# Three steps of an attention loop change place: a context cast, the high part of one tile, and the operations on v

## The chip, the cores and the metric

The kernel runs on one core of a Trainium2 chip. TensorE, VectorE, ScalarE and GpSimd compute; SyncE (SP) only issues DMAs. Each engine works through its own list of instructions in order, and the lists meet at semaphores. The metric is the device time of one execution in microseconds (us), as the median of several runs.

## The reference

Three residual blocks follow each other on x (4 batches of 64 tokens, 256 wide), each on its own layer normalisation of x:

```python
x = x + xattn(layernorm(x), ctx_512)      # 16 heads of 64; 1024 keys of width 128 in each batch
x = x + bank(layernorm(x))                # gelu(scores / norm * sqrt(2048)) over 2048 fixed keys k, times v
x = x + ffn(layernorm(x))                 # 8 experts, each takes its 17 best tokens of a batch
```

The change lies in the first block, and in work for the second that runs beside it. In the first block q = layernorm(x) Wq, keys and values are context times Wk and Wv, then softmax(q k / 8) v, and the projection with Wo and bo. In the second, k and v are inputs of 2048 x 256.

## The kernel before, in words

**The tiles.** Wk is folded into the queries, so that a score is query times context. The block is cut into 32 tiles: four batches b, and eight tiles of 128 rows (two heads by 64 tokens) in each. Tile g has scores of 128 x 1024 in PSUM. For each tile TensorE forms the scores (L522, matmuls on L535), VectorE takes the row maximum (L1132) and turns it into a bias (L1134), ScalarE computes the exp into one of three `probs` buffers (L860), the probabilities are transposed, and six steps later (`LAG`) TensorE multiplies them by the context (L571).

**High and low parts.** Precise float32 products are made from float16: a value is split into a high part (its cast to float16) and a low part (the rest). Contexts, probabilities, k and v are all split so. A context is cast by ScalarE (`context_hi`, L811, cast on L813), its low part is a subtraction on GpSimd (`context_lo`, L375, L377), and then SP issues one DMA that transposes both parts (`turn_context`, L319, L323). Batch b's first tile (g = 8b) waits for that DMA on TensorE.

**Two ways to transpose.** The tiles in `dma_tiles` (19 of the 32; tiles 0, 1, 2, 4, 5, 7, 8, ... 26) are transposed by DMA. Their high part goes into one of four staging slots by ScalarE (`staged_hi`, L841, cast on L845), the low part by GpSimd (`staged_lo`, L400, L407), and SP issues the DMA (L327). GpSimd makes tile 0's high part itself (L404). The other tiles (3, 6, 9, ... and 27 to 31) are turned by TensorE (L477), with copies on ScalarE (L810) and subtractions on VectorE (L996). Four pieces of k go through the same staging (`k_at`).

**The order.** It is written out by hand: each engine has a loop over the tiles or steps g (GpSimd L419, SP L328, TensorE L719, ScalarE L846, VectorE L1125), and the tables `ctx_at`, `k_at` and `v_ops` say at which g an extra piece is put into them. `ctx_at` places contexts 1, 2 and 3 at g = 3, 9 and 18, on ScalarE, GpSimd and SP alike. On SP the load of context 3 follows at g = 3. `v_ops` places twelve operations on v in GpSimd's loop, at the odd g from 3 to 25, behind whatever else stands at that g: for each of four pieces a scaling (L414), a cast (L416) and a subtraction (L418). The last subtraction completes the v split, for which TensorE's second block and SP's load of w1 into v's region wait.

**Waits that matter here.** The scores of tile g need the exp of tile g - 2, as there are two score buffers. The exp of tile g needs the low part of tile g - 3, as there are three `probs` buffers. On VectorE, the reciprocal of four tiles' row sums (L1148) stands at g = 5, 9, ...; TensorE spreads it over the partitions one step later (`spread_recip`, L543, L556). At g = 27 GpSimd computes a power (L366) for the normalisation of x1's first half; VectorE's normalisation (L1014) waits for it, TensorE transposes the result (L608), ScalarE casts it (L836) and VectorE subtracts (L996, into `wk_sb`), all within the loop. The spreading at step 30 waits for that subtraction. In the third block GpSimd scales b2 (L462) while VectorE subtracts low parts of w1 (L994).

Of the kernel before, what the change touches and what calls it, by code (L numbers as in the profile page):

```python
# [8 lines left out]
ALU = mybir.AluOpType  # L9
# [14 lines left out]
def perceiver_kernel(nc, x, ctx_in, wq, wk, wv, wo, bo, bank_k, bank_v, router_w, w1, b1, w2, b2, out):  # L24
# [22 lines left out]
    with ExitStack() as stack:  # L47
        def sb(name, shape, dt=F32):
            return stack.enter_context(nc.sbuf_tensor(name, shape, dt))
        def sem(name):  # L50
            return stack.enter_context(nc.semaphore(name))
# [72 lines left out]
        probs = region_p[:, :].rearrange("p (n k) -> p n k", n=3)  # L124
# [57 lines left out]
        w1_lo = sem("w1_lo")  # L182
        first_scaled, first_split = sem("first_scaled"), sem("first_split")
        v_lo = sem("v_lo")
        part_hi, part_lo = sem("part_hi"), sem("part_lo")
        part_turned = [sem(f"part_turned{n}") for n in range(STAGES)]
        ctx_turned = [sem(f"ctx{b}_turned") for b in range(B)]
        nmax_ok = sem("nmax_ok")
# [58 lines left out]
        STEPS = TILES + 2  # L247
        ctx_at = {3: 1, 9: 2, 18: 3}
        k_at = {12: 0, 15: 1, 21: 2, 24: 3}
        POOL_HI = 1  # L250
        staged_items = []
        for g in range(TILES):
            staged_items += [("p", g)] if g in dma_tiles else []
            staged_items += [("k", k_at[g])] if g in k_at else []
        item_no = {key: n for n, key in enumerate(staged_items)}
        def slot(key):
            return item_no[key] % STAGES
        def turned_count(key):
            return 16 * (item_no[key] // STAGES + 1)
        v_ops = {3 + 2 * n: n for n in range(12)}  # L260
        def place(h):
            m, r = divmod(h, 2)
            return 2 * (4 * (m // 4) + 2 * (m // 2 % 2) + r) + m % 2
# [94 lines left out]
        def _(pool):  # L358
            steps = 0
            def link(ins):  # L360
                nonlocal steps
                steps += 1
                ins.then_inc(pool_step, 1)
                pool.wait_ge(pool_step, steps)
# [33 lines left out]
                link(pool.tensor_copy(ident16[:, :], ident[:, :]))  # L398
                pool.sem_inc(consts, 1)
            def staged_lo(key, src):  # L400
                n = item_no[key]
                if n < POOL_HI:
                    pool.wait_ge(exped, key[1] + 1)
                    link(pool.tensor_copy(staged[:, slot(key), 0], src))  # L404
                else:
                    pool.wait_ge(part_hi, n - POOL_HI + 1)
                pool.tensor_tensor(staged[:, slot(key), 1], src, staged[:, slot(key), 0], ALU.subtract).then_inc(part_lo, 1)  # L407
            def value_op(n):
                piece, op = divmod(n, 3)
# [34 lines left out]
            n = 2  # L444
# [362 lines left out]
        def _(act):  # L807
# [38 lines left out]
            for g in range(STEPS):  # L846
# [6 lines left out]
                if g < TILES:  # L853
                    act.wait_ge(maxed, g + 1)
                    if g >= 3:
                        if g - 3 in dma_tiles:
                            act.wait_ge(part_lo, item_no["p", g - 3] + 1)
                        else:
                            act.wait_ge(turned, first_unit(g - 3) + 2)
                    act.activation(probs[:, g % 3, :], score_ps(g), ACT.Exp, bias=nbias[:, g:g + 1],  # L860
                                   accum_out=den[:, g:g + 1]).then_inc(exped, 1)
                if g == 0:
                    qk_hi_part(2)
                    qk_hi_part(3)
                if g in (2, 3):
                    qk_hi_part(2 * g)
                    qk_hi_part(2 * g + 1)
                if g in dma_tiles and g >= POOL_HI:
                    act.wait_ge(exped, g + 1)
                    staged_hi(("p", g), probs[:, g % 3])  # L870
                if g >= 6 and (g - 6) % GT == 0:
                    recip_copy((g - 6) // GT)
                if g in ctx_at:
                    context_hi(ctx_at[g])
                if g in k_at:
                    n = k_at[g]
# [108 lines left out]
        def _(dve):  # L985
# [47 lines left out]
            def query_copy(n):  # L1033
                dve.wait_ge(q_ps, n + 1)
                dve.tensor_copy(qhT[:, 2 * n:2 * n + 2, :], bank(1, MISC if n == 2 else PV)).then_inc(q_dve, 1)
# [89 lines left out]
            for g in range(STEPS):  # L1125
# [16 lines left out]
                    qk_lo_part(n + 1)  # L1142
                if g in (1, 3):
                    query_copy((g + 3) // 2)
                if g >= 5 and (g - 5) % GT == 0:
                    k = (g - 5) // GT
                    dve.wait_ge(exped, GT * k + GT)
                    dve.reciprocal(rden[:, GT * k:GT * k + GT], den[:, GT * k:GT * k + GT]).then_inc(recip, 1)  # L1148
# [104 lines left out]
```

## Time and profile before

| what | us |
|---|---|
| median of 3 runs (228.55, 228.65, 232.82) | 228.65 |
| the profiled execution | 228.53 |
| its span | 226.7 |

| engine | busy us in the span | share |
|---|---|---|
| TensorE, matmuls (PE) | 207.9 | 92% |
| ScalarE (ACT) | 143.0 | 63% |
| VectorE (DVE) | 128.1 | 56% |
| GpSimd (POOL) | 126.7 | 56% |

The span is the stretch of the profile; the execution's own time is 1.83 us more. Times in the rows are counted from the span's start. The attention loop takes the stretch up to about 124 us, the bank block follows, and the experts begin at about 175 us. A row of the timeline gives start, duration, engine, line, operation and tiles, and in brackets the idle time ahead of it with what ended it.

### The profile page before, as it was taken

To read this page: it belongs to the slowest core of one execution; us is meant where nothing else is said; L and a number is where in the kernel's file an instruction comes from. 1 tells how busy PE (TensorE), PEld (TensorE's weight loads), DVE (VectorE), ACT (ScalarE), POOL (GpSimd) and SP (SyncE) were. 2 spreads that over 40 slices of the span, in tenths; PEclk is the share of its full clock that TensorE was granted. 3 is DMA by queue.
4 is the path that set the end of the run, shared out by engine and by line. 5 is a ranking of instruction groups with operands and counts; after the bars stand their busy time and mean duration, and the time that the engine had idled before them with its cause. 6 is when DMAs were issued, how large, how long until landed. Compare 5 with 4: busy or idle time off the path is not lost.

```text
span 226.7 us, 5280 instructions
## 1 busy us (share of the span) xinstructions
PE 207.9 (92%) x2159; PEld 157.4 (69%) x2159; DVE 128.1 (56%) x239; ACT 143.0 (63%) x245; POOL 126.7 (56%) x97
## 2 busy tenths in 40 slices
PE   0799989999999999999999999996976998999992
PEld 0666547877777877887789598853865776777750
DVE  2258876656657664536776116358368755666302
ACT  2267789888978979547667675188465854552210
POOL 2028569999999999996429960006300694111111
PEclk9999999999999999999999999998899699999999
DMA  6999999999999798795599999800400079762001
GB/s 183 336 407 425 321 203 233 171 160 134 203 169 199 145 199 164 134 197 95 95 313 382 246 194 320 292 26 1 185 3 0 6 279 320 257 192 72 3 0 46
DMA packets 68208, 41.44 MB, mean 183 GB/s; under 512 B 54604, under 2 KB 64532, under 8 KB 67860
## 3 DMA queue, kind: packets, MB, share of 16 engines
q1 hardware_dynamic: 68184, 41.10, 72.4%
q8 instruction: 17, 0.28, 0.5%
q14 instruction: 7, 0.06, 0.1%
HBM read 27.21 MB, written 0.26 MB: 121 GB/s over the span
## 4 chain that ended last, share of the span: by engine, by line
PE 68%; issue 16%; POOL 7%; DVE 4%; ACT 3%; POOLq 0%; DVEq 0%; ACTq 0%
PE ps L571 19%; PE ps L535 18%; PE ps L477 5%; POOL region_p L462 5%; PE ps L621 5%; PE ps L636 5%; PE ps L496 4%; PE ps L600 3%; POOL region_t L467 2%; PE ps L502 2%; PE ps L589 2%; PE ps L556 2%; PE ps L629 2%; DVE region_t L996 1%; DVE region L1055 1%
## 5 line engine op out<-in xcount | busy, mean ns | idle before, releaser
L1132 DVE TENSOR_REDUCE nmax<-ps 128x1 f32<-128x1024 f32 x32 | 39.1, 1223 | 25.9 <-PE ps L535 25.9
L571 PE MATMUL ps<-region_t,region_c 128*128 128x128 f16 x768 | 47.6, 219 | 0.0
L535 PE MATMUL ps<-region_x,region_q 128*128 128x512 f16 x192 | 46.5, 379 | 1.0 <-ACT region_p L860 1.0
L571 PEld LDWEIGHTS ps<-region_t,region_c 128*128 128x128 f16 x768 | 45.3, 98 | 3.0
L860 ACT ACTIVATE region_p<-ps,nbias 128x1024 f32<-128x1024 f32 x32 | 35.8, 1119 | 14.2 <-DVE nbias L1134 14.2
L407 POOL TENSOR_TENSOR region<-region_p,region 128x1024 f16<-128x1024 f32 x19 | 40.3, 2132 | 5.3 <-ACT region L845 4.8
L535 PEld LDWEIGHTS ps<-region_x,region_q 128*128 128x128 f16 x192 | 17.5, 98 | 18.0 <-issue 1.9
L996 DVE TENSOR_TENSOR region_t<-ps,region_t 128x512 f16<-128x512 f32 x34 | 22.1, 686 | 10.3 <-ACT region_t L900 5.4
L467 POOL TENSOR_TENSOR region_t<-region_t 68x256 f16<-68x256 f32 x8 | 5.3, 668 | 29.1 <-ACT region_t L935 29.1
L845 ACT CAST region<-region_p 128x1024 f16<-128x1024 f32 x18 | 18.8, 1046 | 0.5
L810 ACT CAST region_t<-ps 128x512 f16<-128x512 f32 x26 | 13.9, 588 | 6.9 <-PE ps L477 6.8
L366 POOL TENSOR_TENSOR rstd<-vare,mhalf 128x1 f32<-128x1 f32 (+1 forms) x5 | 2.9, 588 | 26.4 <-DVE vare L1008 26.4
L462 POOL TENSOR_SCALAR region_p<-region_p,slot_prob 68x256 f32<-68x256 f32 x8 | 10.8, 1362 | 9.0 <-DVE slot_prob L1210 9.0
L477 PEld LDWEIGHTS ps<-ident,region_p 128*128 128x128 f32 x104 | 12.0, 140 | 2.4
L477 PE MATMUL ps<-ident,region_p 128*128 128x128 f32 x104 | 13.6, 274 | 0.0
L978 ACT CAST region<-ps 68x256 f16<-68x256 f32 x8 | 2.9, 363 | 16.1 <-PE ps L716 16.1
L636 PE MATMUL ps<-region_v,region_t 128*128 128x256 f16 x96 | 12.3, 285 | 0.6 <-DVE region_t L996 0.5
L377 POOL TENSOR_TENSOR region_c<-ctx_in,region_c 128x1024 f16<-128x1024 f32 x4 | 8.5, 2128 | 6.3 <-ACT region_c L813 6.3
L1199 DVE SCALAR_TENSOR_TENSOR region_t<-ps,b1T 128x272 f32<-128x272 f32 x16 | 7.1, 442 | 8.1 <-PE ps L681 8.1
L636 PEld LDWEIGHTS ps<-region_v,region_t 128*128 128x128 f16 x96 | 9.6, 102 | 2.8 <-issue 0.9
L1221 DVE SCALAR_TENSOR_TENSOR region_t<-ps,slot_prob,region_p 68x256 f32<-68x256 f32 x8 | 3.8, 480 | 13.6 <-PE ps L708 13.6
L414 POOL TENSOR_SCALAR region_k<-region_k 128x1024 f32<-128x1024 f32 x4 | 11.1, 2769 | 0.0
(162 smaller groups left out, 378.3 us busy)
## 6 DMA issues: line engine op xcount, KB each, us to landing
region<-in_L_ffn_w_dram SPq DMA_DIRECT2D x4, 1024.0 KB, 6.8
region_k<-in_L_ffn_w_dram SPq DMA_DIRECT2D x4, 1024.0 KB, 8.5
region_q<-in_L_ffn_w_dram SPq DMA_DIRECT2D x4, 1024.0 KB, 10.8
region_c<-in_L_ffn_w_dram SPq DMA_DIRECT2D x4, 1024.0 KB, 7.3
ctx_in<-in_ctx_dram SPq DMA_DIRECT2D x4, 512.0 KB, 7.6
region_k<-in_L_attn_v_dram SPq DMA_DIRECT2D x1, 2048.0 KB, 16.1
region<-in_L_attn_k_dram SPq DMA_DIRECT2D x1, 2048.0 KB, 18.8
region_a<-in_L_xattn_Wq_dram SPq DMA_DIRECT2D x2, 512.0 KB, 5.7
```

The costliest lines, as they stand in the source:

```text
L407: pool.tensor_tensor(staged[:, slot(key), 1], src, staged[:, slot(key), 0], ALU.subtract).then_inc(part_lo, 1)
L462: pool.tensor_scalar(b2_bc[:, e, :], b2_bc[:, e, :], slot_prob[:, e:e + 1], None, ALU.mult).then_inc(b2_scaled, 1)
L477: mm = pe.transpose(dst, src, idn)
L535: mm = pe.matmul(score_ps(g)[:, half * BANK:(half + 1) * BANK], qt[:, qw, b, 2 * t:2 * t + 2, :], ctxT[:, b % 2, cw, half * BANK:(half + 1 ...
L571: mm = pe.matmul(bank(1, PV)[:, q * P:(q + 1) * P], ctx_sb[:, b, cw, c], pT[:, g % TURNED, pw, c, :], start=(c == 0 and cw + pw == 0), sto ...
L621: mm = pe.matmul(bank(j, n), xT_split[:, xw, c, j * P:(j + 1) * P], kT[:, n, kw, c, :], start=(c == 0 and xw + kw == 0), stop=(c == DC - 1 ...
L636: mm = pe.matmul(bank(j, 0)[:, 0:D], actT[:, aw, j, i, :], v_split[:, vw, i * D:(i + 1) * D], start=(i == 0 and aw + vw == 0), stop=(i == ...
L810: act.copy(dst, bank(1, u % 2)).then_inc(turn_act, 1)
L845: act.copy(staged[:, slot(key), 0], src).then_inc(part_hi, 1)
L860: act.activation(probs[:, g % 3, :], score_ps(g), ACT.Exp, bias=nbias[:, g:g + 1], accum_out=den[:, g:g + 1]).then_inc(exped, 1)
L996: return dve.tensor_tensor(dst, src, hi, ALU.subtract)
L1132: dve.tensor_reduce(nmax[:, g:g + 1], score_ps(g), AX.X, ALU.max, negate=True).then_inc(nmax_ok, 1)
```

## The change

In neutral words: (1) ScalarE casts context 1 after the exp of tile 4 and no longer after the exp of tile 3. GpSimd and SP keep their places for that context (g = 3) and wait there. (2) The high part of tile 4 is made by VectorE, at g = 5 behind the row maximum and ahead of the reciprocal, as the larger of the probabilities and themselves, written as float16. GpSimd waits for it on a new semaphore; ScalarE has no step for tile 4. (3) Each of the twelve operations on v comes one g later: 4, 6, ... 26.

```diff
-        POOL_HI = 1
+        hi_by_pool, hi_by_dve = ("p", 0), ("p", 4)
+        act_items = [key for key in staged_items if key not in (hi_by_pool, hi_by_dve)]
-        v_ops = {3 + 2 * n: n for n in range(12)}
+        v_ops = {4 + 2 * n: n for n in range(12)}
             def staged_lo(key, src):
-                n = item_no[key]
-                if n < POOL_HI:
+                if key == hi_by_pool:
                     pool.wait_ge(exped, key[1] + 1)
                     link(pool.tensor_copy(staged[:, slot(key), 0], src))
+                elif key == hi_by_dve:
+                    pool.wait_ge(part_hi_dve, 1)
                 else:
-                    pool.wait_ge(part_hi, n - POOL_HI + 1)
+                    pool.wait_ge(part_hi, act_items.index(key) + 1)
                 pool.tensor_tensor(staged[:, slot(key), 1], src, staged[:, slot(key), 0], ALU.subtract).then_inc(part_lo, 1)
 ...  (ScalarE's loop)
+                if g == 4:
+                    context_hi(1)
-                if g in dma_tiles and g >= POOL_HI:
+                if ("p", g) in act_items:
                     act.wait_ge(exped, g + 1)
                     staged_hi(("p", g), probs[:, g % 3])
-                if g in ctx_at:
+                if g in ctx_at and g != 3:
                     context_hi(ctx_at[g])
 ...  (VectorE's loop)
+                if g == 5:
+                    dve.wait_ge(exped, 5)
+                    dve.tensor_tensor(staged[:, slot(hi_by_dve), 0], probs[:, 4 % 3, :], probs[:, 4 % 3, :],
+                                      ALU.max).then_inc(part_hi_dve, 1)
                 if g >= 5 and (g - 5) % GT == 0:
                     k = (g - 5) // GT
                     dve.wait_ge(exped, GT * k + GT)
```

## Rows read from the trace of the kernel before

**Rows 1.** Busy time by stretch: PE, PEld, DVE, ACT, POOL, granted clock, DMA share, GB/s.
```profile
33.20:153.80 120.60, 120.58 (x1270) 94.33 (x1271) 68.52 (x125) 89.50 (x147) 90.98 (x60) 1.00 0.91 193
```

**Rows 2.** Chain of waits from 31 to 33 us: start, duration, what.
```profile
31.04 0.93 ACT region_c L813
31.97 1.12 ACT region_p L860 x2
33.08 0.14 issue
```

**Rows 3.** Timeline from 32 to 43 us: the steps that the front of the loop rests on.
```profile
32.05 2.12 POOL L377 TENSOR_TENSOR region_c<-ctx_in,region_c 128x1024 f16<-128x1024 f32 x1 [1.97 <-ACT region_c L813]
...
33.11 0.17 DVE L1148 RECIPROCAL rden<-den 128x4 f32<-128x4 f32 x1
...
33.22 1.46 PE L535 MATMUL ps<-region_x,region_q 128*128 128x512 f16 x6 [1.02 <-ACT region_p L860]
...
34.20 2.27 SPq L323 DMA_TRANSPOSE region_x<-region_c  x1
...
34.51 0.60 PE L556 MATMUL ps<-ident,rden 128*128 128x128 f32 x4
...
37.00 4.22 POOL L407 TENSOR_TENSOR region<-region_p,region 128x1024 f16<-128x1024 f32 x2
...
39.01 1.46 PE L535 MATMUL ps<-region_x,region_q 128*128 128x512 f16 x6
...
42.46 1.13 ACT L860 ACTIVATE region_p<-ps,nbias 128x1024 f32<-128x1024 f32 x1
```

**Rows 4.** Line 994, two operands from SBUF: min/median/max ns, first and last start.
```profile
L994 DVE SCALAR_TENSOR_TENSOR region_x<-region_q,region_x x2: 1215/1217/1219, 185.4 to 186.5; 128x1024 f16<-128x1024 f32 x2
```

**Rows 5.** Line 462 as a whole, and timeline rows where it meets line 994.
```profile
L462 POOL TENSOR_SCALAR region_p<-region_p,slot_prob x8: 917/920/2891, 177.7 to 185.6; 68x256 f32<-68x256 f32 x8
...
177.68 1.83 POOL L462 TENSOR_SCALAR region_p<-region_p,slot_prob 68x256 f32<-68x256 f32 x2 [8.96 <-DVE slot_prob L1210]
178.87 1.27 DVE L994 SCALAR_TENSOR_TENSOR region_v<-region_c,region_v 128x1024 f16<-128x1024 f32 x1
...
185.55 2.89 POOL L462 TENSOR_SCALAR region_p<-region_p,slot_prob 68x256 f32<-68x256 f32 x1
185.39 2.35 DVE L994 SCALAR_TENSOR_TENSOR region_x<-region_q,region_x 128x1024 f16<-128x1024 f32 x2
```

**Rows 6.** The context's transposing DMA: landing from 30 to 45 us, and all three.
```profile
DMA to landing us min/median/max: 4.3/4.3/4.3
...
DMA to landing us min/median/max: 4.3/4.4/6.8
```

**Rows 7.** Timeline of GpSimd, tiles 25 to 27.
```profile
100.44 2.13 POOL L418 TENSOR_TENSOR region_v<-region_k,region_v 128x1024 f16<-128x1024 f32 x1
104.57 2.13 POOL L407 TENSOR_TENSOR region<-region_p,region 128x1024 f16<-128x1024 f32 x1 [2.00 <-ACT region L845]
106.66 0.57 POOL L366 TENSOR_TENSOR rstd<-vare,mhalf 128x1 f32<-128x1 f32 x1
```

**Rows 8.** Timeline from 107 to 115 us: what follows the power, in order of time.
```profile
107.26 0.47 DVE L1014 TENSOR_SCALAR xn<-x,mv,rstd 128x256 f32<-128x256 f32 x1 [1.22 <-POOL rstd L366]
...
109.08 1.11 ACT L860 ACTIVATE region_p<-ps,nbias 128x1024 f32<-128x1024 f32 x1 [1.80 <-DVE nbias L1134]
...
110.39 1.07 ACT L810 CAST region_t<-ps 128x512 f16<-128x512 f32 x2
...
111.35 1.13 ACT L860 ACTIVATE region_p<-ps,nbias 128x1024 f32<-128x1024 f32 x1
...
112.46 0.38 ACT L836 CAST wk_sb<-ps 128x256 f16<-128x256 f32 x1
...
112.87 0.42 DVE L996 TENSOR_TENSOR wk_sb<-ps,wk_sb 128x256 f16<-128x256 f32 x1 [0.29 <-ACT wk_sb L836]
...
114.31 0.60 PE L556 MATMUL ps<-ident,rden 128*128 128x128 f32 x4
```

More of the change, by code:

```diff
@@ L184, in perceiver_kernel @@
         v_lo = sem("v_lo")
-        part_hi, part_lo = sem("part_hi"), sem("part_lo")
+        part_hi, part_hi_dve, part_lo = sem("part_hi"), sem("part_hi_dve"), sem("part_lo")
         part_turned = [sem(f"part_turned{n}") for n in range(STAGES)]
```

## The prediction

> **What bounds the kernel now.** I read the busy time by stretch first, because a share over the whole span mixes stages. From 33.2 to 153.8 us TensorE is busy 120.58 of 120.60 us at granted clock 1.00, which is the 2.4 GHz level [rows 1]: there any delay or gain of TensorE goes straight into the time, and nothing else does. So the questions are where TensorE stops just before that stretch, and which new wait the change puts into it. The chain of waits answers the first [rows 2]: ScalarE casts the second context (0.93 us of the chain), then runs the exp of tile 4 (1.12), and 0.14 later TensorE starts the scores of tile 6. The timeline shows that start at 33.22 with 1.02 us of idle time ahead of it [rows 3]. That idle time is what the change can win at most, 0.4% of the span. In the same rows I then looked at what the moved steps feed: GpSimd's low part of the context (32.05 to 34.17), its transposing DMA on SP's queue (34.20), and TensorE's first use of that context, the scores of tile 8 (39.01). Last I followed GpSimd's queue to its end, since all twelve operations on v move on it.
>
> **The front: ScalarE.** The cast and the exp change places. The exp runs 31.04 to 32.16, and its release reaches TensorE 0.14 later, at 32.30 instead of 33.22: 0.92 of the 1.02 us goes. The cast then ends at 33.09 instead of 31.97. ScalarE also loses the cast of tile 4; that alone saves nothing, as TensorE is the one that is full behind it.
>
> **The front: VectorE.** The new max reads two SBUF operands of 1024 float32 columns. The nearest row is the two-operand subtraction from SBUF with the same shape and types, 1217 ns [rows 4]; I take 1.22. It stands where the reciprocal of tiles 0 to 3 stood, at 33.11 [rows 3], with its exp done by then. It ends at 34.33 and the reciprocal at about 34.45. Behind the reciprocal waits TensorE's spreading of it, which started at 34.51; it now starts at 34.57 or so. TensorE thus finishes the scores of tile 6 at 33.6 and idles for almost a microsecond before the reciprocal arrives. **The whole win is given back here: the front term is +0.06, not -0.92.** The split of tile 3 and the row maximum of tile 6, next on VectorE, end no later than before.
>
> **The front: GpSimd and SP.** GpSimd started the context's low part 0.08 after the cast (31.97 to 32.05), so now at 33.17, and reads SBUF while VectorE's max, begun at 33.11, reads two SBUF operands. The trace before has such a meeting in the expert stage [rows 5]: GpSimd's scaling of b2 takes 920 ns, but the one begun at 185.55, 0.16 after a pair of two-operand VectorE subtractions (185.39 to 187.74), took 2.89 and ended at 188.44, 0.70 after the pair. It was held until VectorE was done and then needed 0.22 less than its full time. So I take GpSimd as held until 34.33; the low part (2.12) ends at 34.33 + 2.12 - 0.22 = 36.23. The bounds are no hold at all (33.17 + 2.12 = 35.29) and the other order (below).
>
> SP issues the context's transposing DMA 0.03 after the low part and it lands 4.3 us after the issue; the three such transfers of the run took 4.3 to 6.8 [rows 6]. Before, it landed at 38.5, just half a microsecond ahead of tile 8's scores at 39.01. Now: 36.23 + 0.03 + 4.3 = 40.56, and the scores start at about 40.6. **Term: +1.6 us.** It swallows the 0.06 above, being later on the same engine. With no hold it would be 39.62 and +0.65; with 6.8 us to land, +4.1.
>
> The load of the fourth context and the transpose of tile 4 stand behind that DMA on SP. The load is wanted at tile 18, the transpose at step 10; both have several tiles of room. On GpSimd tile 4's low part now comes ahead of the first v operation, tile 5's behind it: its end moves by as much as the context's (34.17 to 36.23), from 41.22 [rows 3] to about 43.3. The exp of tile 8 waits for that one; it started at 42.46 and is itself moved to about 44.1 by the 1.6 above, so it hides there with some 0.8 to spare.
>
> **The back: twelve operations on v.** Each is unchanged in work; one tile later swaps it with the low parts beside it, which come forward by its length, and an exp waits for the low part of three tiles before. The last is different [rows 7]. Before, the last subtraction (2.13) ran at 100.44 in front of tile 26's low part, and GpSimd then idled 2.00 us until ScalarE's cast for it. Now it comes after that low part, and the idle time stays unused. Queued behind it is the power for x1's first half (106.66), which so starts 2.09 later, at 108.75 (in the time of before; the front shift moves all of this alike). VectorE's normalisation waits for that power: 107.26 had ended 1.22 us of waiting [rows 8], so it becomes 109.35. Behind it on VectorE stands the row maximum of tile 28, hence the exp of tile 28: 109.08 becomes 111.17 to 112.28 (the scores of tile 30, at 112.14 before, wait 0.3 for it). From there ScalarE runs without a gap: the copies of tile 27 (1.07) to 113.35, the exp of tile 29 from 113.24 (0.11 before the copies end, as before), the cast of x1's transpose 1.11 after that at 114.35 (0.38), VectorE's subtraction 0.03 later at 114.76 (0.42), ending 115.18. TensorE's spreading of the seventh group's reciprocals needs this; 0.14 later is 115.32 against 114.31. **Term: +1.0 us.** So 1.1 of the 2.1 us hide under TensorE's own queue. The bounds are 0 (some step has room that I don't see) and 2.1. SP's load of w1 into v's region needs the v split too, done at 108.8; it stands behind the load that waits for tile 26's transpose, which lands no earlier than 106.7 + 4.3, so it finds the split done.
>
> **The sum** against the profiled execution: 228.53 + 1.6 + 1.0 = 231.1. Span 226.7 and 1.83 outside it, which stays. The median shown is 0.12 higher, so 231.2, which is 1.1% more.
>
> **A rule weighed.** The rows show GpSimd held by VectorE once; they also show a VectorE subtraction begun at 178.87 while a GpSimd scaling, the second of the pair begun at 177.68 and ending at 179.51, was under way, and it took 1.27, only 0.05 more than its usual time [rows 4, 5]. The Trainium skill, "SBUF — State Buffer", section "Who interferes with whom", says that a VectorE instruction with two SBUF inputs and a GpSimd instruction that reads SBUF exclude each other, and that whichever issues first blocks the other fully. By that rule the 1.27 row should have been about 1.9, so the trace bears out one of its two directions. With VectorE first the rule gives the 231.2 above, with GpSimd first the 231.9 of the second rival.
>
> **The rivals.**
> 1. No hold between VectorE and GpSimd (they read different bytes, and the scaling's rows come from another operation). Front +0.65, back +1.0: 230.3. For it speaks the 1.27; against it the 2.89. Chance 0.2.
> 2. GpSimd is first. My two starts are 33.11 and 33.17, closer than I can tell. Then the max would wait until 35.29 and end at 36.51; the reciprocal ends at 36.63, the spreading starts at 36.75 instead of 34.51, and with everything behind it in order the front term is +2.2: 231.9. Against it: GpSimd's first 0.22 seems not to need the operands, and the 1.27. Chance 0.13.
> 3. Slower by over 2%: the context's transpose takes 6.8 us to land, as one of the three did. The mechanism is tile 8's scores alone; it decides from a landing at 42.6, since 3.6 + 1.0 = 4.6 us is 2%. 228.65 + 4.1 + 1.0 = 233.8. The 6.8 belongs to a later one; in the stretch around this one the row says 4.3, and the DMAs ahead of it and behind it stay. Chance 0.06.
> 4. Faster than before: the idle 1.02 goes and nothing comes in its place, 228.65 - 0.92 = 227.7. It would need the max in under 0.3 us (for the reciprocal to be there when the scores of tile 6 end), a landing in under 2.8 us, and room for the late power. No row has any of the three. Chance 0.05.
>
> **How the numbers follow.** The forecast of 231.2 has 0.5; the remaining 0.06 is for sizes outside all of these. The range of 229.5 to 232.3 holds the forecast with its unknowns (the back term from 0 to 2.1 about the likeliest front), rival 1 and rival 2, some 0.8 together. A change of 2%, 4.6 us, is about what a measurement of this kernel can tell from no change; by that bound: faster 0.01, within 0.93, slower 0.06 (rival 3).
>
> **What would show it.** In the profile after: the exp of tile 4 at about 31 and TensorE's idle of 1.02 gone at 32.3 but an idle of nearly 1 us ahead of the spreading at 34.6, released by VectorE's reciprocal (the give-back); GpSimd's second context subtraction recorded at 3 us or more, ending near 36.2 (the hold; 2.12 and 35.3 for rival 1); TensorE idle about 1.6 us ahead of tile 8's scores, released by a DMA (the front term); GpSimd idle 4 us ahead of tile 26's low part and the power 2.1 us behind it; TensorE idle 1.0 us ahead of the spreading near 117, released by VectorE (the back term). The prediction is wrong in its core if TensorE has no DMA wait at tile 8, or if it stays full through step 30.

## The result, and the profile after

The changed kernel took 233.09 us (median of 231.6, 232.9, 233.28 and 234.04); the kernel before took 230.69 in the same measurement (228.55, 228.65, 232.74 and 232.82). The ratio of the two is 1.0191, with an interval of 1.0097 to 1.0284. That ratio, like every ratio given below, leaves out executions more than 1.5% above the fastest of their kernel, which are the two upper ones of before: the mean of the changed kernel's four, 232.96, over 228.60; over all four of before it would be 1.0098. So it is slower, by an amount near 2% or near 1% according to what it is set against. By the medians it is 1.0%, close to the 1.1% that was forecast, but the median of before falls between two pairs of executions 4 us apart: that closeness is luck. **The forecast was 231.2 with a range of 229.5 to 232.3: wrong, by 1.9 us, and the range missed.**

The page of the changed kernel (its profiled execution is the 234.04): the span, the busy time of each engine, the granted clock in tenths over 40 slices, and the engines' shares of the chain of waits.

```profile
span 232.2 us, 5280 instructions
...
PE 211.2 (91%) x2159; PEld 158.9 (68%) x2159; DVE 129.3 (56%) x240; ACT 142.2 (61%) x244; POOL 128.1 (55%) x97
...
PEclk9999999999999999999999999999799599999999
...
PE 59%; issue 16%; POOL 11%; DVE 5%; ACT 5%; DMA 2%; POOLq 0%; DVEq 0%; ACTq 0%
```

The same two rows of before:

```profile
PEclk9999999999999999999999999998899699999999
...
PE 68%; issue 16%; POOL 7%; DVE 4%; ACT 3%; POOLq 0%; DVEq 0%; ACTq 0%
```

The span is 5.5 us longer than before's 226.7. The row of clocks shows two dips (7 and 5) at about 160 to 187 us; before has dips there too (8, 8 and 6), less deep. They lie in the bank and expert stages, which the change does not touch. So the first thing to do is to cut the span by stage.

**By stage.** The cuts are starts of TensorE's work, read from each kernel's timeline: the first scores, the scores of tile 8 ([rows 3] for before), the seventh spreading of reciprocals ([rows 8]), the first scores of the bank, and the first matmuls on the slots' probabilities. The experiments of the next section stand in the same table; all in us, each from one profiled execution.

| kernel | until first scores | to tile 8 | to 7th spreading | to bank | bank | rest | span |
|---|---|---|---|---|---|---|---|
| before | 15.72 | 23.29 | 75.30 | 10.03 | 52.06 | 50.33 | 226.7 |
| before, run again | 15.99 | 23.30 | 75.30 | 10.03 | 52.19 | 49.95 | 226.8 |
| **changed** | 16.75 | **24.92** | **76.32** | **10.19** | 53.01 | 51.05 | 232.2 |
| changed, second time | 16.30 | 24.90 | 76.26 | 10.19 | 52.83 | 50.93 | 231.4 |
| changed, third time | 16.83 | 24.93 | 76.31 | 10.19 | 53.00 | 51.05 | 232.3 |
| front alone | 16.13 | 24.91 | 75.31 | 10.03 | 51.21 | 49.96 | 227.5 |
| v later alone | 16.82 | 23.29 | 76.30 | 10.19 | 52.06 | 50.36 | 229.0 |
| context early | 16.06 | 22.35 | 75.30 | 10.03 | 52.85 | 50.93 | 227.5 |
| swap alone | 16.52 | 23.91 | 75.31 | 10.03 | 52.16 | 49.96 | 227.9 |
| max behind | 16.75 | 23.85 | 76.31 | 10.20 | 51.22 | 49.93 | 228.3 |
| fills, before | 16.84 | 23.29 | 75.30 | 10.03 | 51.20 | 51.56 | 228.2 |
| fills, changed | 16.43 | 24.92 | 76.26 | 10.19 | 51.19 | 51.58 | 230.6 |
| context early, b2 early | 15.79 | 22.34 | 75.30 | 10.03 | 52.81 | 50.00 | 226.3 |
| the same with fills | 15.69 | 22.34 | 75.30 | 10.03 | 51.20 | 48.02 | 222.6 |

Read columns, not rows. The three columns of the attention loop repeat within 0.06 us wherever the same edit is in; they hold 1.63 + 1.02 + 0.16 = **2.81 us** of the change. The other 2.7 us of the longer span stand in columns whose instructions the change does not touch: 1.03 before the first scores, 0.95 in the bank, 0.72 behind it.

**The front** in the timeline of the changed kernel (start, duration, engine, line, operation, tiles, idle time ahead); these answer to [rows 3].

```profile
33.05 1.05 ACT L815 CAST region_c<-ctx_in 128x1024 f16<-128x1024 f32 x1
33.31 1.46 PE L537 MATMUL ps<-region_x,region_q 128*128 128x512 f16 x6
34.14 1.22 DVE L1151 TENSOR_TENSOR region<-region_p 128x1024 f16<-128x1024 f32 x1
34.18 3.17 POOL L378 TENSOR_TENSOR region_c<-ctx_in,region_c 128x1024 f16<-128x1024 f32 x1 [3.06 <-ACT region_c L815]
35.27 0.17 DVE L1156 RECIPROCAL rden<-den 128x4 f32<-128x4 f32 x1
35.55 0.62 PE L558 MATMUL ps<-ident,rden 128*128 128x128 f32 x4 [0.78 <-issue]
37.38 1.69 SPq L324 DMA_TRANSPOSE region_x<-region_c  x1
41.67 1.47 PE L537 MATMUL ps<-region_x,region_q 128*128 128x512 f16 x6 [1.53 <-DMA region_x<-region_c]
42.27 2.13 POOL L409 TENSOR_TENSOR region<-region_p,region 128x1024 f16<-128x1024 f32 x1
44.63 1.13 ACT L862 ACTIVATE region_p<-ps,nbias 128x1024 f32<-128x1024 f32 x1
...
107.24 2.13 POOL L409 TENSOR_TENSOR region<-region_p,region 128x1024 f16<-128x1024 f32 x1 [3.82 <-ACT region L847]
109.33 2.13 POOL L420 TENSOR_TENSOR region_v<-region_k,region_v 128x1024 f16<-128x1024 f32 x1
111.42 0.57 POOL L367 TENSOR_TENSOR rstd<-vare,mhalf 128x1 f32<-128x1 f32 x1
112.03 0.47 DVE L1018 TENSOR_SCALAR xn<-x,mv,rstd 128x256 f32<-128x256 f32 x1 [3.31 <-POOL rstd L367]
113.85 1.11 ACT L862 ACTIVATE region_p<-ps,nbias 128x1024 f32<-128x1024 f32 x1 [3.89 <-DVE nbias L1138]
117.42 0.42 DVE L1000 TENSOR_TENSOR wk_sb<-ps,wk_sb 128x256 f16<-128x256 f32 x1 [0.50 <-ACT wk_sb L838]
117.99 0.62 PE L558 MATMUL ps<-ident,rden 128*128 128x128 f32 x4 [0.36 <-DVE wk_sb L1000]
```

Take 1.03 off to compare with before, since the first scores start that much later. The scores of tile 6 then start at 32.28 (33.22 before): won. The spreading starts at 34.52 (34.51 before): given back, as the max (34.14 to 35.36) stands ahead of the reciprocal. (The row names `issue` as what ended TensorE's 0.78 us of idle time there, so the profile shows no release for it; but the reciprocal ended at 35.44, 0.11 ahead, and in experiment 9, with the max behind the reciprocal, the wait is gone.) GpSimd's low part of the context, which takes 2.12 alone, is recorded at 3.17; its DMA is issued 0.03 behind it and lands 4.25 later; and TensorE waits 1.53 us for it ahead of tile 8.

**The back** is the part of the fence behind the dots; it answers to [rows 7, 8]. The last operation on v (L420) now stands between tile 26's low part (L409) and the power (L367), and GpSimd's idle time ahead of that low part has grown from 2.00 to 3.82. From the power on, every step is late, down to the spreading (117.99).

The chain of waits of the changed kernel says the same for the front (start, length, what):

```profile
33.17 0.94 ACT region_c L815
...
34.18 3.19 POOL region_c L378
...
37.38 4.25 DMA region_x<-region_c
...
41.67 1.47 PE ps L537 x6
```

Before, the chain ran here through ScalarE to the scores of tile 6 and then along TensorE [rows 2]; now it runs through GpSimd and a DMA to the scores of tile 8.

### The profile page after: what moved, and what is told of

It reads as the page before. It is cut to its first block, busy times and chain, and to the rows that moved or that the text cites. A ratio compares the mean times of both kernels' runs of the same rounds, so it can differ in the third digit from the quotient of the medians.

```text
span 232.2 us, 5280 instructions
## 1 busy us (share of the span) xinstructions
PE 211.2 (91%) x2159; PEld 158.9 (68%) x2159; DVE 129.3 (56%) x240; ACT 142.2 (61%) x244; POOL 128.1 (55%) x97
## 4 chain that ended last, share of the span: by engine, by line
PE 59%; issue 16%; POOL 11%; DVE 5%; ACT 5%; DMA 2%; POOLq 0%; DVEq 0%; ACTq 0%
PE ps L573 15%; PE ps L537 14%; POOL region_p L464 5%; PE ps L638 5%; PE ps L623 4%; PE ps L479 4%; PE ps L498 4%; PE ps L602 3%; POOL region_t L469 2%; PE ps L504 2%; DMA region_x<-region_c 2%; PE ps L591 2%; PE ps L631 2%; POOL region_c L378 1%; PE ps L558 1%
## 5 line engine op out<-in xcount | busy, mean ns | idle before, releaser
L409 POOL TENSOR_TENSOR region<-region_p,region 128x1024 f16<-128x1024 f32 x19 | 40.4, 2134 | 7.2 <-ACT region L847 6.5
L367 POOL TENSOR_TENSOR rstd<-vare,mhalf 128x1 f32<-128x1 f32 (+1 forms) x5 | 3.0, 590 | 28.3 <-DVE vare L1012 28.3
L847 ACT CAST region<-region_p 128x1024 f16<-128x1024 f32 x17 | 17.8, 1046 | 0.5
L378 POOL TENSOR_TENSOR region_c<-ctx_in,region_c 128x1024 f16<-128x1024 f32 x4 | 9.6, 2398 | 8.0 <-ACT region_c L815 8.0
L638 PE MATMUL ps<-region_v,region_t 128*128 128x256 f16 x96 | 12.8, 291 | 1.0 <-DVE region_t L1000 0.9
```

The costliest lines, as they stand in the source:

```text
L378: pool.tensor_tensor(ctx_sb[:, b, 1], ctx_in32[:, b % 2], ctx_sb[:, b, 0], ALU.subtract).then_inc(ctx_lo, 1)
L638: mm = pe.matmul(bank(j, 0)[:, 0:D], actT[:, aw, j, i, :], v_split[:, vw, i * D:(i + 1) * D], start=(i == 0 and aw + vw == 0), stop=(i == ...
L847: act.copy(staged[:, slot(key), 0], src).then_inc(part_hi, 1)
```

## The experiments

**Theory:** the change itself costs what its two waits show in the loop, 2.6 to 2.8 us; what else was measured comes from the clock that TensorE is granted, which differs between executions of one and the same kernel. **Rivals:** one of the two parts costs nothing; the hold of GpSimd is no hold; the change itself costs another microsecond or more in a later stage.

**1. The kernel before once more**, no edit, so that its spread is known.

> The kernel before, unchanged, to see how far two executions of one program differ. In the changed kernel's profile 5.5 us more span lie in four places: ahead of the first scores (16.75 against 15.72 us), first scores to tile 8's scores (24.92 against 23.29), from there to the spreading of the seventh group of reciprocals (76.32 against 75.30), and from there to the end (114.25 against 112.43). Theory: the second and third place are the change, the first and last are the execution. Then this run has 23.3 and 75.3 in the middle places, and its first and last place lie anywhere between 15.7 and 16.8, and 112.4 and 114.3. Rival: first and last belong to the change too; then this run has 15.7 and 112.4 again, within 0.1.

Twelve executions: median 230.14, from 228.2 to 232.77; the 35 of the kernel before beside them: median 228.86, from 228.03 to 233.41; ratio 0.9985 [0.9933, 1.0037]. One kernel measured twice has medians 1.3 us apart and spreads over 5 us. The 35 lie in three heaps: 18 up to 228.9, 8 from 229.7 to 231.5, 9 from 232.4. A median jumps from heap to heap, so means and stages are what to compare.

**2 and 3. Each half alone.** The front alone is the changed kernel with v back in its place; v later alone is the kernel before with v moved.

```diff
-        v_ops = {4 + 2 * n: n for n in range(12)}      (2: in the changed kernel)
+        v_ops = {3 + 2 * n: n for n in range(12)}
-        v_ops = {3 + 2 * n: n for n in range(12)}      (3: in the kernel before)
+        v_ops = {4 + 2 * n: n for n in range(12)}
```

> The two steps at the front (context cast behind tile 4's exp, tile 4's high part by VectorE), with the operations on v at their old places. Theory: first scores to tile 8's scores 24.9 us (+1.6), from there to the seventh spreading 75.3 as before (the power for x1 is not late); time 1.6 us over the kernel before. Rival (the late power is not what costs at the back, the front's delay of GpSimd is): 76.3 in the second stretch, time 2.6 over.

> The kernel before with only the operations on v one tile later. Theory: 23.3 us to tile 8's scores, 76.3 from there to the seventh spreading (+1.0, TensorE waiting for the subtraction behind the late power), time 1.0 over. Rival (the back only suffers because the front made GpSimd late): 23.3 and 75.3, time as before.

Front alone: median 231.2, mean 230.89, ratio 1.0089 [1.005, 1.0128]. v later alone: 229.82, mean 229.87, ratio 1.0024 [0.9979, 1.007]. By the table the front costs 1.62 and nothing later on, and v later costs nothing in front, 1.00 at the spreading and 0.16 behind it. They add up to what the changed kernel shows (1.63, 1.02, 0.16). The total times do not show the halves: by the means the front alone is 0.8 above the 230.11 of the kernel before and v later alone 0.2 below it, where 1.6 and 1.0 over were expected. The timeline of v later alone has the whole back term by itself:

```profile
105.66 2.13 POOL L407 TENSOR_TENSOR region<-region_p,region 128x1024 f16<-128x1024 f32 x1 [3.90 <-ACT region L845]
107.75 2.13 POOL L418 TENSOR_TENSOR region_v<-region_k,region_v 128x1024 f16<-128x1024 f32 x1
110.44 0.47 DVE L1014 TENSOR_SCALAR xn<-x,mv,rstd 128x256 f32<-128x256 f32 x1 [3.30 <-POOL rstd L366]
116.41 0.62 PE L556 MATMUL ps<-ident,rden 128*128 128x128 f32 x4 [0.36 <-DVE wk_sb L996]
```

and that of the front alone has GpSimd's long subtraction but, at the back, VectorE's old wait (1.21, as 1.22 in [rows 8]) and no idle time ahead of the spreading:

```profile
33.51 1.22 DVE L1151 TENSOR_TENSOR region<-region_p 128x1024 f16<-128x1024 f32 x1
33.55 3.17 POOL L378 TENSOR_TENSOR region_c<-ctx_in,region_c 128x1024 f16<-128x1024 f32 x1 [3.06 <-ACT region_c L815]
...
109.30 0.41 DVE L1018 TENSOR_SCALAR xn<-x,mv,rstd 128x256 f32<-128x256 f32 x1 [1.21 <-POOL rstd L367]
...
116.35 0.60 PE L558 MATMUL ps<-ident,rden 128*128 128x128 f32 x4
```

**4. The context early:** the kernel before with the second context placed two tiles sooner on ScalarE, GpSimd and SP, which takes the 1.02 us of [rows 3] away and puts nothing in its place.

```diff
-        ctx_at = {3: 1, 9: 2, 18: 3}
+        ctx_at = {1: 1, 9: 2, 18: 3}
```

> The kernel before with the second context cast, its low part and its transpose placed at tile 1 and not at tile 3, nothing else changed. Theory: the idle 1.02 us of TensorE is only the cast ahead of tile 4's exp; with the cast in ScalarE's idle time at 23.4 us and the low part in GpSimd's at 25.6, nothing takes its place: first scores to tile 8's scores 22.4 us (-0.9), then 75.3; time 0.9 under the kernel before. Rival (another wait is hidden just behind the cast, such as the transposes at the DMA or the row maximum): 23.0 to 23.3, time as before.

The stretch to tile 8 took 22.35 instead of 23.29, 0.94 less; the 12 executions had a mean of 229.66, ratio 0.9999 [0.9951, 1.0046]. The wait is gone and yet the time is the same. Its bank and the rest behind it took 1.4 us more (52.85 and 50.93 against 52.06 and 50.33), at a lower mean clock (0.975 against 0.983); experiments 7 to 12 and the table of clocks go after that.

**5. The changed kernel again**, no edit, with the kernel before beside it.

> The changed kernel, unchanged, on the same chip and beside the same runs of before as its neighbours. Theory: the change is 2.6 to 2.8 us in the loop (24.9 and 76.3 us in its two stretches again) and the rest of the first measurement is where TensorE's clock rises and falls in an execution: over a dozen executions the median lies 2.0 to 3.2 over that of before, and the lowest 2.6 over the lowest. Rival: the change costs in the later stages as well (a longer stretch at the 1.2 GHz level behind TensorE's idle time); then the median lies 4 to 5 over.

Six executions from 230.63 to 234.67, mean 232.85; the kernel before 230.12 over 11. That is 2.7 more, ratio 1.0123 [1.0042, 1.0204]; the lowest of each, 230.63 and 227.84, are 2.8 apart.

**6. The swap alone:** the kernel before with the cast behind the exp of tile 4, but tile 4's high part left to ScalarE and v in its place, so that VectorE has no max.

```diff
+                if g == 4:
+                    context_hi(1)
...
-                if g in ctx_at:
+                if g in ctx_at and g != 3:
```

> The kernel before with the second context cast behind tile 4's exp as the one edit: tile 4's high part stays with ScalarE, the operations on v stay. Theory: without VectorE's max GpSimd's low part of the context is not held, 2.12 us and not 3.17, and only the cast's 1.1 us reach the transposing DMA: first scores to tile 8's scores 23.9 us, +0.65 against before and 1.0 less than with the max; TensorE's wait there is still released by the DMA. Rival (the long low part came from something else than the max, such as DMA traffic): 3.2 us and 24.9.

The timeline of the swap alone:

```profile
33.94 2.13 POOL L377 TENSOR_TENSOR region_c<-ctx_in,region_c 128x1024 f16<-128x1024 f32 x1 [3.06 <-ACT region_c L813]
34.37 0.60 PE L556 MATMUL ps<-ident,rden 128*128 128x128 f32 x4
...
36.10 1.68 SPq L323 DMA_TRANSPOSE region_x<-region_c  x1
...
40.43 1.47 PE L535 MATMUL ps<-region_x,region_q 128*128 128x512 f16 x6 [0.60 <-DMA region_x<-region_c]
```

Without the max the subtraction takes 2.13, the spreading has no wait, and tile 8 is 0.62 late instead of 1.62. **So 1.0 of the front's 1.6 us is VectorE's max holding GpSimd, and 0.6 is the later cast.** The subtraction is at 3.17 or 3.18 in all five profiles with the max just ahead of it, and at 2.12 or 2.13 in those without. (Time 229.83, ratio 1.0027 [0.9963, 1.0092].)

**7 and 8. Fills:** both kernels with 15 more matmuls in TensorE's list, ahead of three waits of the bank and expert stages. Nothing reads what they write.

```diff
+            def fill(dst, n):
+                for _ in range(n):
+                    pe.matmul(dst, xT_split[:, 0, 0, 0:P], xT_split[:, 0, :, :], start=True, stop=True)
...  (behind the first spreading of slot probabilities)
+            fill(bank(0, 0), 8)
...  (ahead of the second transpose of x2)
+            fill(bank(1, 2), 2)
...  (ahead of the second gather)
+            fill(bank(1, 0), 5)
```

> The kernel before with 15 matmuls of 512 columns, whose results nobody reads, put into three waits of TensorE in the bank block (8 behind the first spreading of probabilities, 2 ahead of the second transpose of x2, 5 ahead of the second gather). Theory: with these waits filled TensorE stays at the 2.4 GHz level to the end of the experts' first pass, so the executions of one kernel differ less, by where the clock first rises (about 1 us): highest under 231.5 instead of 233.4, and from bank scores to the slot probabilities 51.2 us, as in the profile without a low stretch. Rival (the spread of before comes from elsewhere): lowest 228.0 and highest 233 as before, or slower by the 3.3 us that the matmuls take.

> The changed kernel with the same 15 matmuls. Theory: 2.6 to 2.8 us over the run with them in the kernel before, in the median as in the lowest, as the loop alone sets the difference. Rival (the change also costs through the clock in the bank block): the difference of the two with matmuls is under 2.6 by less than the loop's stretches say, and that without them is 4.

With fills the kernel before took 228.52 (mean 228.42, ratio 0.9968 [0.9902, 1.0035]), the changed one 232.27 (mean 231.98, ratio 1.0124 [1.0069, 1.0178]). The bank took 51.2 in both, so the extra 0.9 to 1.8 us that it has in most rows of the table is the clock; the front alone and the max behind, whose profiles have no low stretch, took 51.2 without fills. But between each other the two are 3.6 apart in the means, more than was expected. The stretches of low clock in the profiles show why the fills settled less than they should. First the kernel before without fills (windows: length, busy PE, PEld, DVE, ACT, POOL, granted clock, DMA share, GB/s):

```profile
157.38:160.79 3.41, 2.93 (x15) 1.96 (x14) 1.95 (x3) 2.26 (x5) 3.08 (x4) 0.50 0.00 0
177.86:181.27 3.41, 3.41 (x31) 2.27 (x28) 3.20 (x4) 2.69 (x5) 3.41 (x3) 0.50 0.02 5
```

Then the same with fills, its windows and the row of its timeline just ahead of the second:

```profile
154.00:176.00 22.00, 19.23 (x225) 13.82 (x223) 15.07 (x41) 13.94 (x29) 6.01 (x6) 1.00 0.14 50
190.00:193.40 3.40, 3.40 (x44) 2.83 (x41) 1.77 (x3) 2.99 (x6) 0.67 (x1) 0.50 1.04 374
```

```profile
189.09 0.60 PE L716 MATMUL ps<-region_t,region 68*128 68x256 f16 x4 [1.77 <-POOL region_t L467]
```

Without fills the first low stretch (clock 0.50, the 1.2 GHz level) starts at 157.38, half a microsecond after TensorE had stood still for 2.01 us, waiting for ScalarE. With them that wait shows as 0.28 and the clock is 1.00 throughout, but the next wait, 1.77 us for GpSimd's first sum at 189.09, has a low stretch behind it. I had not filled that one. A single profile cannot show that the filling took the low stretch away, as the front alone and the max behind have the 2.01 us wait too and no low stretch behind it. But all six executions of each kernel with fills had a mean clock of 0.990 or more, where without fills 9 of 69 of before had it and 2 of 16 of the changed kernel.

**9. The max behind the reciprocal:** the changed kernel with its VectorE block moved.

```diff
-                if g == 5:                                   (ahead of the reciprocal)
...
+                if g == 5:                                   (behind it and the split of tile 3)
                     dve.wait_ge(exped, 5)
                     dve.tensor_tensor(staged[:, slot(hi_by_dve), 0], probs[:, 4 % 3, :], probs[:, 4 % 3, :],
                                       ALU.max).then_inc(part_hi_dve, 1)
```

> The changed kernel with VectorE's max two steps further back: behind the reciprocal of tiles 0 to 3 and behind the split of tile 3. Theory: the reciprocal no longer waits for the max, so TensorE spreads it right behind the scores of tile 6, without the 0.8 us of idle time; GpSimd's low part of the context has run for 1.8 us when the max begins and is not held (2.1 us), so the transpose is issued 1.0 us earlier than in the changed kernel: first scores to tile 8's scores 23.9 us, then 76.3 as the operations on v stay late. Rival (GpSimd, being first, holds the max): the max is recorded at 1.3 to 1.5 us instead of 1.22, the rest alike. Rival (the order on VectorE is what cost, not the hold): 3.2 us for the low part and 24.9.

Its timeline:

```profile
34.17 2.13 POOL L378 TENSOR_TENSOR region_c<-ctx_in,region_c 128x1024 f16<-128x1024 f32 x1 [3.07 <-ACT region_c L815]
34.60 0.60 PE L558 MATMUL ps<-ident,rden 128*128 128x128 f32 x4
35.82 1.56 DVE L1161 TENSOR_TENSOR region<-region_p 128x1024 f16<-128x1024 f32 x1
36.33 1.69 SPq L324 DMA_TRANSPOSE region_x<-region_c  x1
40.60 1.47 PE L537 MATMUL ps<-region_x,region_q 128*128 128x512 f16 x6 [1.43 <-DMA region_x<-region_c]
```

GpSimd is not held (2.13), the spreading has no wait, and the stretch to tile 8 takes 23.85, 0.56 more than before and 1.07 less than with the change as made. And the max, begun while GpSimd's subtraction ran (34.17 to 36.30), took 1.56 instead of 1.22, a little more than the 1.3 to 1.5 of the rival in the expectation: here GpSimd held VectorE. (Time 230.14, ratio 1.0042 [0.9977, 1.0107]; the back term of 1.01 is still in it.)

**10. The context early, and GpSimd's scalings of b2 spread out:** three of the eight first, each other one behind the sum of an expert, so that the first sum need not wait for all eight.

```diff
-            for e in range(E):
+            def scale_b2(e):
                 pool.tensor_scalar(b2_bc[:, e, :], b2_bc[:, e, :], slot_prob[:, e:e + 1], None, ALU.mult).then_inc(b2_scaled, 1)
+            for e in range(3):
+                scale_b2(e)
...  (in the loop over experts, behind y's low part)
+                if e + 3 < E:
+                    scale_b2(e + 3)
```

> The second context at tile 1 (as in the run with that one edit), and in the experts GpSimd's eight scalings of b2 no longer in one row: three ahead, the other five each behind a low part of y. Theory: the row of eight, which VectorE's two-operand subtractions hold up twice, ends at 188.4 us of the span in the kernel before and TensorE waits up to 1.8 us behind it; with three ahead that wait goes. First scores to tile 8's scores 22.4, then 75.3, last stage 1.0 to 1.8 us shorter than 50.0 to 50.9; time 2 to 2.7 under before. Rival (TensorE is the bound in the experts in any case, and the wait returns one expert later): last stage as before, time 0.9 under.

Mean 228.37 against 230.03 of the kernel before, ratio 0.9951 [0.9893, 1.0009]: not told apart from no change, and 1.7 us where more was expected. The rest behind the bank took 50.00, at the 1.2 GHz level from 174.62 to 181.45. Experiment 4 had a low stretch of the same length there and took 50.93, so by these two profiles the scalings spread out are worth 0.93.

**11. The changed kernel a third time.**

> The changed kernel a third time, for more executions: theory, as for the second time, 24.9 and 76.3 in its profile, and pooled over all executions of both kernels a mean 2.7 to 3.2 over that of before, although the medians (each kernel's times lie in two or three clusters) stand 4 apart. Rival: the mean stands 4 or more over as well.

Mean 233.80 against 230.03, ratio 1.0188 [1.0136, 1.024]. That is 3.8 more, with stages as in the other two profiles; all six executions had a mean clock of 0.969 to 0.976, where the kernel before had 0.98 or above in five of its eleven.

**12. Experiment 10 with the fills of 7.**

> The run with the early context and b2 in between, with the 15 matmuls in TensorE's waits of the bank block added. Theory: the stretch at the 1.2 GHz level that the matmuls moved to 190 us in the kernel before followed TensorE's idle time behind the row of b2 scalings; with that gone as well TensorE stays at 2.4 GHz to the end, the executions lie within 1.5 us of each other, and the median is 3 or more under before. Rival: the low stretch comes elsewhere, the spread stays at 3 us.

Median 224.87, from 224.05 to 225.56, ratio 0.9799 [0.9747, 0.9851]: about 2% faster than the kernel before, with a spread of 1.5 us. Its page:

```profile
span 222.6 us, 5310 instructions
...
PEclk9999999999999999999999999999999999999999
...
PE 73%; issue 15%; POOL 5%; DVE 3%; ACT 2%; POOLq 0%; DVEq 0%; ACTq 0%
```

and the window of the experts, in which the clock fell before:

```profile
176.00:220.00 44.00, 41.84 (x485) 30.74 (x481) 24.36 (x36) 19.45 (x39) 14.00 (x16) 1.00 0.43 145
```

No slice is below 9, GpSimd has 5% of the chain where before gives it 7% and the changed kernel 11%, and the DMA of the latter is not in it.

**All executions by their clock.** Each result gives every execution's mean granted clock along with its time. Together, the kernel before with its rerun (57 + 12 executions; the first four have no clock on record) has a mean of 230.15 and the changed kernel (4 + 6 + 6) one of 233.23: 3.08 more. Set out by the clock (number of executions, mean us):

| mean granted clock | before | changed | context early | with b2 early |
|---|---|---|---|---|
| 0.990 and 0.991 | 9, 228.4 | 2, 230.7 | none | none |
| 0.982 and 0.983 | 24, 228.4 | none | 1, 227.6 | none |
| 0.974 to 0.978 | 19, 231.0 | 11, 233.3 | 8, 229.4 | 6, 228.4 |
| 0.969 to 0.970 | 17, 232.6 | 3, 234.6 | 3, 231.0 | none |

In these lines the changed kernel is 2.0 to 2.3 us slower; the context early is 1.6 us faster (0.8 in the one execution at 0.98), more than the 0.94 of its stage, and with b2 early it is 2.6 us. And 14 of the 16 executions of the changed kernel are in the lower two lines, where before has 36 of 69. Before's means of each line, weighted 2 : 11 : 3 as the changed kernel's executions lie, give 230.97; so by this table 0.8 of the 3.08 us is a worse share of clocks and 2.3 the change at like clock. But the lines are coarse. The place of a low stretch counts too (the upper two lines of before have one time), and the start of the span, up to 1.15 us apart between profiles, is not in the mean clock. The halves show how coarse: v later alone, 1.16 slower by its stages, lies in the same lines from 0.5 under before to 2.4 over it, and the front alone, 1.62 by its stages, 0.5 to 2.6 over. So 2.3 is a rough second reading, and the 2.81 of the stages is the one to keep. The fills agree: of their executions, the changed kernel's six (0.990 to 0.996) and the four of the kernel before at 0.990 to 0.993 (mean 229.1) are 2.9 apart; the other two of before, at 0.999 and 1.000, were what made it 3.6.

**Left open:** why the changed kernel has the lower clocks more often. Being slower does not explain it, since the context early, which is shorter, has them in 11 of 12 and v later alone in 3 of 12. No run tells whether that share belongs to the kernel or to when its waits fall.

## Why the prediction was wrong, step by step

**What bounds the kernel** stood: TensorE in the loop, so that each of its new waits went into the time whole.

**The give-back at the reciprocal** (+0.06): right. The spreading came 0.01 later than before, less the later start; the idle time that was won at tile 6 stands ahead of it (0.78).

**GpSimd held by the max** (low part to end at 36.23): right. It ended at 37.35, 36.32 less the 1.03. Experiment 6 takes the max away and the hold with it, so this is shown. Rival 1 (no hold, +0.65) is what experiment 6 measured with the max left out: +0.62.

**The landing** (4.3, tile 8 at 40.6): right, 4.25 and 40.64. Rival 3's 6.8 came in none of the profiles: this context's transpose landed 4.2 to 5.0 after its issue. Rival 2 (GpSimd first) did not happen as the change was made, since GpSimd started 0.04 after VectorE, but experiment 9 shows its mechanism.

**The cover at tile 8's exp** (0.8 to spare): thinner than said. Tile 5's low part ended at 44.40, or 43.37 against my 43.3, but the exp was ready at 44.63, so 0.23 was left. It still hid.

**The back term** (+1.0): right, +1.02. By the time of before, the steps were forecast for 108.75 (power), 109.35 (normalisation), 111.17 (exp of tile 28) and 115.32 (spreading); with the 1.03 and the 1.63 taken off they came at 108.76, 109.37, 111.19 and 115.33. Only the idle time ahead of the spreading was not 1.0 in one piece, as I had written of the profile: it shows as 0.36 there, and the rest in smaller delays ahead of it.

**Missed: 0.16 behind the spreading.** Before, the matmuls behind it started 0.44 after it (114.31 to 114.75); now 0.60 (117.99 to 118.59). It is in experiments 3 and 9 too, which move v, and not in 2. The trace places it in TensorE's loading of weights for those matmuls, which starts 0.57 behind the start of the spreading (118.56) and not 0.33 (114.64); why is not shown. My term ended with the start of the spreading.

**The step that failed is the last line of the sum and the range made from it.** The sum of waits, 2.6, stands against 2.81 in the stages. But I set it on the profiled execution, took 0.12 for the way from there to the median of the runs shown, and so on 228.65. Those three runs, 228.55, 228.65 and 232.82, already spread by 4.3 us, more than all my terms together. I gave the upper one no term, no rival and no place in the range: the clock, which differs between executions, was put at nothing without a reason, and the range took in unknown prices of the waits alone. The runs put before at 230.15 over 69 executions; 230.15 + 2.6 = 232.7 would have been the same sum on a fair base, 0.4 below the 233.09 and already above the range's upper end; with the 2.81 of the stages it is 233.0, and the 16 executions of the changed kernel have a mean of 233.23. In executions at a clock of 0.99 the changed kernel did take 230.7.

**The rule weighed.** I said that the trace bore out one of the rule's two directions and set the 1.27 us row of [rows 5] against the other. With the same operations on both sides, experiment 9 shows the other direction: VectorE started 0.48 before GpSimd's end and took 0.34 longer. The Trainium skill, "SBUF — State Buffer", section "Who interferes with whom", says that the first to issue has the shared access and the second is blocked: by that, an estimate, the max ends at 36.30 + 1.22 = 37.52, and the trace has 37.38. So the rule was the better guide than my single row, which has another pair of operations and which no run explains. What it did to the sum was nothing, as VectorE was first.

## What to carry to other kernels

When a step is moved for the sake of one wait, follow what it feeds to the next use by the bound engine: here a won 0.9 us at tile 6 was lost to the reciprocal, and the transposed context cost 1.6 at tile 8. Do not let a VectorE operation with two operands from SBUF start just ahead of a GpSimd subtraction on the chain; two places later in the same list, begun behind that subtraction, it cost 1.1 us less. And look at the spread of the runs shown before adding terms smaller than it: compare stages first, and executions at like clock only as a rough second reading, and give the base of the sum a range of its own.

## What the runs showed of the hardware

**The clock goes with the heaps.** One kernel took 227.8 to 233.4 us; its means go from 228.4 at a mean clock of 0.98 and above to 232.6 at 0.97. The low stretches looked at begin behind waits of TensorE. In the changed kernel (windows, columns as above):

```profile
162.95:166.36 3.41, 3.41 (x17) 2.70 (x17) 0.69 (x1) 0.71 (x2) 1.35 (x3) 0.50 0.43 102
166.40:180.00 13.60, 10.50 (x160) 8.47 (x159) 9.33 (x28) 7.43 (x16) 0.55 (x1) 1.00 0.13 52
180.01:186.84 6.83, 6.83 (x123) 5.62 (x120) 4.39 (x8) 5.28 (x10) 3.95 (x3) 0.50 0.02 5
```

TensorE had stood still for 2.01 us up to 160.72, some 2 us ahead of the first. The clock is low for 10.2 us in these two stretches, 6.8 in the two of before. Such a wait does not always bring one. In the front alone the same wait is there, and the clock stays at 1.00 (the row of the wait, then the window behind it; no slice of that page's row of clocks is below 9):

```profile
158.92 1.23 PE L631 MATMUL ps<-ident,region_t 128*128 128x128 f32 x8 [2.01 <-ACT region_t L895]
```

```profile
161.00:166.00 5.00, 4.93 (x44) 4.33 (x44) 2.01 (x3) 2.67 (x5) 1.50 (x3) 1.00 0.48 196
```

What differs between the two is not shown. With matmuls whose results nobody reads in that wait, no profile had a low stretch there (experiments 7, 8 and 12); together with the waits shortened in experiment 12 none was left but at the very end of the span: mean clock 0.994 to 1.000 in all six executions. The start of the span differs too. Before, the first eight matmuls of L496 took 2.92 us and the next eight 1.99, and the scores begin at 15.72; in the changed kernel (L498) and in v later alone the first eight took 3.75 and the next eight 1.99, and the scores begin at 16.75 and 16.82. None of these kernels differs there. Single matmuls of that line took 379 or 767 ns; that the clock makes this difference is inferred from the factor of two, as the granted clock is given as 1.00 for that stretch. The Trainium skill, "TensorE: Matmul & The Clock Gate", Part 1, says that the gate follows how busy the array has been of late; the traces agree so far as 0.50 was seen behind waits and not where they were filled.

**A held operation is not simply put off.** GpSimd's subtraction, begun 0.04 after VectorE's max of 1.22, took 1.05 longer, not 1.18; VectorE's max, begun 0.48 before GpSimd's end, took 0.34 longer. In both, some 0.13 to 0.14 us of the waiting instruction lay beside the other one.
